# Local attention beside a recurrence: from channels on the partitions to tokens on the partitions

## The edit

The attention is turned round: tokens on the partitions, channels in the free dimension.

- K and Q come from four products each of 256 columns, with the chunk's tokens as the stationary side. The condition vector is subtracted from x beforehand, by GpSimd.
- A shift by one step is now a shift by four partitions. SyncE's queue copies keys and values within SBUF, four transfers for each quarter of the keys and four for the values, and one more each to keep the last eight rows for the next chunk.
- Biases lie along the free dimension, so they are spread over the partitions by three transfers from a small table in HBM, which ScalarE's queue writes first with 4-byte elements.
- Scores are sums over 64 channels, taken by VectorE. The softmax is on 128 partitions and 4 times 16 numbers; its exponential is (1 + tanh(z/2)) / (1 - tanh(z/2)). The matrices of ones and of spreading, and their matmuls, are gone.
- The result is turned back by eight matmuls with the identity, copied by ScalarE in three parts, and projected as before.
- The weight scaling of the two recurrences, in iteration -2, moves behind the scores of chunk 0, and the experts' units are laid on other slots.
- Chunk 1's keys and queries are no longer begun in iteration -2.

The core of the diff:

```diff
+K_SLOT, KD_SLOT, VD_SLOT = 0, 1, 2
+Q_SLOT, QB_SLOT = 4, 5
+PROD_SLOT, SCORE_SLOT = 6, 7
+MAX_SLOT, EXP_SLOT, ALPHA_SLOT = 15, 16, 17
+APPLY_SLOT, SUM_SLOT, TURN_SLOT = 18, 19, 20
+KEEP_TURNED = {24: 0, 26: 1, 28: 2}
+TURN_PARTS = ((0, 4), (4, 6), (6, 8))
+OUT_SLOTS = {25: (0,), 27: (1,), 28: (2,), 29: (3,), 30: (4, 5), 31: (6, 7)}
+X0_SLOT, NOW_SLOT, BASE0_SLOT = 0, 27, 28
+FIRST_VD_SLOT = 8
+W_TILE_SLOT, AV_SLOT = 8, 9
...
 BESIDE_LSTM = Experts([(layer, n) for layer in (W1, W2) for n in range(NET)],
-                      [1] * 10 + [0] * 5 + [1] + [3] * 3 + [2] * 5 + [1] * 2 + [2, 1, 1] * 2)
+                      [0, 1] * 4 + [3, 2, 1, 1, 2, 1, 2] + [3, 2, 3, 2, 3] + [2, 1, 2, 1, 2] + [1, 0, 1, 0, 1, 0, 0])
...
+            def shift_keys(c, u):
+                a = unit(u)
+                sp.wait_ge(kd_ready, UNITS * c + u + 1)
+                if u == 0:
+                    if c == 0:
+                        sp.wait_ge(tail_ready, 2)
+                    need(sp, prod_ready, CB * c)
+                    need(sp, k_tail, 16 * c)
+                if c == NCHUNK - 1:
+                    sp.dma_start(kd3[P - B:P, 2, a], kd_edge[:, a]).then_inc(k_shift[u], 16)
+                sp.dma_start(kd3[B:P, 1, a], kd3[0:P - B, 2, a]).then_inc(k_shift[u], 16)
+                sp.dma_start(kd3[2 * B:P, 0, a], kd3[0:P - 2 * B, 2, a]).then_inc(k_shift[u], 16)
+                sp.dma_start(kd3[0:B, 1, a], kd_tail[B:2 * B, a]).then_inc(k_shift[u], 16)
+                sp.dma_start(kd3[0:2 * B, 0, a], kd_tail[:, a]).then_inc(k_shift[u], 16)
+            def keep_key_tail(c):
+                if c == 0:
+                    sp.wait_ge(edge_kept, 1)
+                for u in range(UNITS):
+                    sp.wait_ge(k_shift[u], 64 * (c + 1))
+                sp.dma_start(kd_tail[:], kd3[P - 2 * B:P, 2, :]).then_inc(k_tail, 16)
+            def shift_values(c):
+                sp.wait_ge(vd_ready, UNITS * (c + 1))
+                need(sp, term_ready, CB * c)
+                need(sp, v_tail, 16 * c)
+                if c == NCHUNK - 1:
+                    sp.dma_start(vd3[P - B:P, 2, :], vd_edge[:]).then_inc(v_shift, 16)
+                sp.dma_start(vd3[B:P, 1, :], vd3[0:P - B, 2, :]).then_inc(v_shift, 16)
+                sp.dma_start(vd3[2 * B:P, 0, :], vd3[0:P - 2 * B, 2, :]).then_inc(v_shift, 16)
+                sp.dma_start(vd3[0:B, 1, :], vd_tail[B:2 * B, :]).then_inc(v_shift, 16)
+                sp.dma_start(vd3[0:2 * B, 0, :], vd_tail[:]).then_inc(v_shift, 16)
...
+                    shift_keys(c, u)
+                if c < NCHUNK - 1:
+                    keep_key_tail(c)
+                shift_values(c)
+                if c < NCHUNK - 1:
+                    keep_value_tail(c)
             sp.wait_ge(combined, EXPERTS * B)
             sp.dma_start(out[:, :, 0:T_LAST], acc[:, :, 0:T_LAST]).then_inc(out_done, 16)
...
-            def project_kq(c, cb):
-                back = 1 if early(c) and c == 0 else 0
-                need(pe, k_ready, CB * c + cb - back)
-                if cb == 0 and not early(c):
+            def keys(c, u):
+                if u == 0:
+                    pe.wait_ge(now_ready, c + 1)
+                    need(pe, turned_ready, 3 * c)
+                elif u == 1:
                     need(pe, x0_ready, c)
-                pe.matmul(k_ps(c, cb), wk_s[:, cb * P:(cb + 1) * P], cols(x_in, CHUNK * c, HALO),
-                          start=True, stop=True).then_inc(k_done, 1)
-                if isinstance(c, int) and c == 0 and cb == 0:
-                    pe.wait_ge(in_q, 16 * 2)
-                need(pe, q_ready, CB * c + cb - back)
-                if cb == 0 and not early(c):
-                    need(pe, term_ready, CB * c)
-                pe.matmul(q_ps(c, cb), wq_s[:, cb * P:(cb + 1) * P], cols(x_in, CHUNK * c + B, CHUNK),
-                          start=True, stop=True).then_inc(q_done, 1)
-            def scores(c, cb):
+                else:
+                    pe.wait_ge(kd_ready, UNITS * c + u - 1)
+                pe.matmul(unit_ps(u), xc_now[:], wk_s[:, unit(u)], start=True,
+                          stop=True).then_inc(k_done, 1)
+            def queries(c, u):
+                if isinstance(c, int) and c == 0 and u == 0:
+                    pe.wait_ge(in_q, 16)
+                if u < 2:
+                    pe.wait_ge(kd_ready, UNITS * c + u + 3)
+                else:
+                    pe.wait_ge(q_ready, UNITS * c + u - 1)
+                pe.matmul(unit_ps(u), x_now[:], wq_s[:, unit(u)], start=True,
+                          stop=True).then_inc(q_done, 1)
+            def turn(c, cb):
+                beside = not (isinstance(c, int) and c <= 2)
                 if cb == 0:
-                    if early(c):
-                        need(pe, shifted_ready, 2 * c)
-                        if c == 0:
-                            pe.wait_ge(akv_ready, 1)
-                    else:
-                        pe.wait_ge(k_ready, CB * c + CB)
-                pe.wait_ge(prod_ready, CB * c + cb + 1)
-                pe.matmul(score_ps(c), ones_head_s[:, cb, :], prod[:, cb % NPROD, :, :], start=(cb == 0),
-                          stop=(cb == CB - 1)).then_inc(score_done, 1)
-            def spread_weights(c, cb):
+                    pe.wait_ge(q_ready, UNITS * c + 3)
+                    if beside:
+                        pe.wait_ge(y_ready, NET * (c - 3) + 2)
+                if cb == TURN_PARTS[1][0] and beside:
+                    pe.wait_ge(gel_ready, NET * HB * (c - 2))
+                if cb == TURN_PARTS[2][0]:
+                    pe.wait_ge(turned_ready, 3 * c + 1)
+                pe.wait_ge(att_ready, CB * c + cb + 1)
+                pe.matmul(turn_ps(cb), att[:, cb, :], identity_s[:], start=True, stop=True,
+                          skip_group_check=True).then_inc(turn_done, 1)
+            def project_out(c, cb):
                 if cb == 0:
-                    pe.wait_ge(low_ready, c + 1)
-                    pe.wait_ge(high_ready, c + 1)
-                    pe.wait_ge(q_ready, CB * c + CB)
+                    pe.wait_ge(q_ready, UNITS * c + 4)
                     if isinstance(c, int) and c == 0:
-                        pe.wait_ge(spread_ready, 1)
-                else:
-                    need(pe, term_ready, CB * c + cb - 1)
-                    if cb == 1 and not (isinstance(c, int) and c < NCHUNK and c <= 2):
-                        pe.wait_ge(gel_ready, NET * HB * (c - 2))
-                    if isinstance(c, int) and c == 0 and cb == 1:
-                        pe.wait_ge(av_out_ready, 1)
-                rows_used = PART_ROW + HEADS
-                pe.matmul(spread_ps(c, cb), spread_s[0:rows_used, cb, :], alpha_parts[0:rows_used, :, :],
-                          start=True, stop=True).then_inc(spread_done, 1)
...
-            def project_out(c, cb):
-                pe.wait_ge(att_ready, CB * c + cb + 1)
-                pe.matmul(proj_ps, wo_s[:, cb, :], att[:, cb % NATT, :], start=(cb == 0),
+                        pe.wait_ge(in_wo, 16)
+                    if not (isinstance(c, int) and c <= 2):
+                        pe.wait_ge(y_ready, NET * (c - 3) + 4)
+                pe.wait_ge(turned_ready, 3 * c + turned_part(cb) + 1)
+                pe.matmul(proj_ps, wo_s[:, cb, :], att_t[:, cb, :], start=(cb == 0),
                           stop=(cb == CB - 1)).then_inc(proj_done, 1)
...
-            act.wait_ge(in_k, 16 * 2)
+            act.dma_start(value_rows, bass.AP(tensor=cond_vecs.tensor, offset=cond_vecs.offset,
+                                              ap=[[1, NVAL], [NVEC, P]]),
+                          allow_slow_non_contiguous=True).then_inc(rows_kept, 16)
+            act.wait_ge(rows_kept, 16)
+            for n, (dst, landed) in enumerate(((bias_k, in_bias_k), (bias_q, in_bias_q), (bias_v, in_bias_v))):
+                first = (V_BK, V_BQ, V_BV)[n]
+                act.dma_start(dst[:], bass.AP(tensor=value_rows.tensor, offset=value_rows.offset + first * P,
+                                              ap=[[0, P], [1, CH]])).then_inc(landed, 16)
+            act.wait_ge(in_cond, 16)
...
-            def query(c, cb):
-                act.wait_ge(q_done, CB * c + cb + 1)
-                if cb == 0:
+            def keep_keys(c, u):
+                act.wait_ge(k_done, UNITS * c + u + 1)
+                if u == 0:
                     need(act, prod_ready, CB * c)
-                act.activation(q_s[:, cb, :], q_ps(c, cb), ACT.Identity, bias=vec[:, V_BQ + cb:V_BQ + cb + 1]).then_inc(q_ready, 1)
+                    need(act, k_tail, 16 * c)
+                need(act, k_shift[u], 64 * c)
+                act.activation(kd3[:, 2, unit(u)], unit_ps(u), ACT.Identity).then_inc(kd_ready, 1)
             def exponent(c):
-                act.wait_ge(shifted_ready, 2 * c + 2)
-                need(act, alpha_ready, c)
```

(185 more changed lines are left out.)

226 lines of the change are left out of this document (115 added, 111 removed).

## What the kernel has to compute

```python
x = x + attention(x, cond)         # L0, 16 heads of 64, on x of shape (4, 256, 128)
x = x + tanh_recurrence(x, cond)   # L1: h = tanh(x_t @ Wx + b + h @ Wh), 256 steps
x = x + lstm(x, cond)              # L2: 4 gates of 128, 256 steps
x = x + gated_experts(x, cond)     # L3: 4 experts of 128 -> 512 -> 128, top 2, and a shared one

def attention(x, ax):
    q = (x @ WQ_w + WQ_b).reshape(Bx, Lx, nh, d)
    k = (x @ WK_w + WK_b).reshape(Bx, Lx, nh, d)
    ak = (ax @ WK_w + WK_b).reshape(Bx, 1, nh, d)
    av = (ax @ WV_w + WV_b).reshape(Bx, 1, nh, d)
    pad_k = jnp.pad(k, ((0, 0), (1, 1), (0, 0), (0, 0)))
    k_shift = jnp.stack([pad_k[:, t:Lx + t] for t in range(3)], axis=3)
    akb = jnp.broadcast_to(ak, (Bx, Lx, nh, d))[:, :, :, None, :]
    avb = jnp.broadcast_to(av, (Bx, Lx, nh, d))[:, :, :, None, :]
    K = jnp.concatenate([akb, k_shift], axis=3)
    V = jnp.concatenate([avb, k_shift], axis=3)
    scores = jnp.einsum('blhd,blhjd->blhj', q, K) / jnp.sqrt(jnp.float32(d))
    alphas = jax.nn.softmax(scores, axis=-1)
    att = jnp.einsum('blhj,blhjd->blhd', alphas, V).reshape(Bx, Lx, nh * d)
    return att @ WO_w + WO_b
```

## Baseline

| | |
|---|---|
| time, median of 3 runs (lowest, highest) | 615.97 us (613.77, 627.19) |
| the profiled execution | 618.61 us, span 616.8 us |
| granted TensorE clock, mean | 0.632 |
| PE busy | 522.3 us (85%) |
| PE weight loads | 404.9 us (66%) |
| DVE busy | 331.1 us (54%) |
| ACT busy | 240.8 us (39%) |
| POOL busy | 190.2 us (31%) |
| chain that ended last | PE 59%; DVE 19%; ACT 10%; issue 6% |
| DMA | 8.00 MB, nearly all in the first 31 us |

### Its profile

One profiled execution on the slowest core, in us unless ns is written; L12 is line 12 of the kernel. 1 busy time (PEld: TensorE's weight loads), 2 busy tenths in 40 slices (PEclk: granted clock), 3 DMA queues, 4 the chain that ended last, 5 costly groups with the idle time before them and its releaser, 6 DMA issues.

```text
span 616.8 us, 15682 instructions
## 1 busy us (share of the span) xinstructions
PE 522.3 (85%) x5315; PEld 404.9 (66%) x5315; DVE 331.1 (54%) x1728; ACT 240.8 (39%) x1312; POOL 190.2 (31%) x499
## 2 busy tenths in 40 slices
PE   6668699869978999799969996998979779878882
PEld 6244286457847885588558955796458667757772
DVE  2883345466546565566556654666455444443437
ACT  1111223224553364526462446244352434443344
POOL 0426645143523443243414251425124111100000
PEclk9957755555795569556965597557655555555558
DMA  7600000000000000000000000000000000000001
GB/s 236 202 1 1 2 1 2 1 2 2 2 3 1 2 2 3 2 2 0 0 0 0 0 0 0 0 1 2 2 1 2 3 1 2 3 1 2 2 0 36
DMA packets 8086, 8.00 MB, mean 13 GB/s; under 512 B 1751, under 2 KB 6492, under 8 KB 8028
## 3 DMA queue, kind: packets, MB, share of 16 engines
q1 hardware_dynamic: 8028, 7.26, 3.8%
HBM read 6.74 MB, written 0.52 MB: 12 GB/s over the span
## 4 chain that ended last, share of the span: by engine, by line
PE 59%; DVE 19%; ACT 10%; issue 6%; POOL 2%; DMA 2%; SPq 1%; DVEq 0%; ACTq 0%; POOLq 0%
PE gates_bank L521 8%; PE y_bank L564 8%; PE k_bank L466 7%; PE k_bank L489 6%; PE gates_bank L525 4%; PE k_bank L446 4%; DVE cell L1002 3%; PE h_bank L552 3%; PE y_bank L552 3%; ACT cell_bank L690 3%; DVE cell_prod L999 3%; PE gates_bank L505 3%; ACT cell L677 3%; DVE h_hi L1006 2%; PE q_bank L453 2%
## 5 line engine op out<-in xcount | busy, mean ns | idle before, releaser
L521 PEld LDWEIGHTS gates_bank<-h_hi,wl_parts 128*128 128x128 f16 x2040 | 93.7, 109 | 62.7 <-DVE h_hi L1006 55.2
L765 POOL TENSOR_TENSOR r_lo<-r_full,r_hi 128x4 f16<-128x4 f32 x256 | 52.0, 203 | 237.1 <-ACT r_full L668 236.7
L999 DVE SCALAR_TENSOR_TENSOR cell_prod<-cell 128x8 f32<-128x8 f32 x256 | 46.7, 183 | 145.6 <-ACT cell L677 143.4
L521 PE MATMUL gates_bank<-h_hi,wl_parts 128*128 128x4 f16 x2040 | 97.0, 169 | 27.2 <-DVE h_hi L1006 26.2
L677 ACT ACTIVATE cell<-gates_bank 128x16 f32<-128x16 f32 x256 | 47.2, 185 | 138.2 <-PE gates_bank L525 134.1
L564 PE MATMUL y_bank<-gel,fw_s 128*128 128x128 f32 x280 | 86.3, 448 | 0.7 <-ACT gel L650 0.2
L690 ACT ACTIVATE cell_bank<-cell 128x4 f32<-128x4 f32 x256 | 45.4, 177 | 87.6 <-DVE cell L1002 87.4
L1006 DVE SCALAR_TENSOR_TENSOR h_hi<-cell,cell_bank 128x4 f16<-128x4 f32 x256 | 40.4, 158 | 63.7 <-ACT cell_bank L690 63.7
L717 POOL TENSOR_TENSOR prod<-q_s,kd_s 128x384 f32<-128x384 f32 x64 | 64.0, 1003 | 25.7 <-ACT q_s L638 15.8
L564 PEld LDWEIGHTS y_bank<-gel,fw_s 128*128 128x128 f32 x280 | 68.3, 325 | 5.2 <-ACT y_all L660 1.6
L552 PE MATMUL y_bank<-x,fw_s 128*128 128x128 f32 x160 | 47.3, 390 | 22.1 <-ACT gel L650 21.8
(11 more groups left out here) (183 smaller groups left out, 929.3 us busy)
## 6 DMA issues: line engine op xcount, KB each, us to landing
fw_s<-in_fw SPq DMA_DIRECT2D x10, 256.0 KB
x_in<-in_xT SPq DMA_DIRECT2D x1, 512.0 KB, 3.5
wk_s<-in_wk SPq DMA_DIRECT2D x1, 512.0 KB, 4.3
wv_s<-in_wv SPq DMA_DIRECT2D x1, 512.0 KB, 5.9
wq_s<-in_wq SPq DMA_DIRECT2D x1, 512.0 KB, 5.6
spread_f<-in_spread SPq DMA_DIRECT2D x1, 512.0 KB
wo_s<-in_wo SPq DMA_DIRECT2D x1, 512.0 KB, 6.3
out_y<-acc SPq DMA_DIRECT2D x1, 448.0 KB, 3.3
```

The costliest lines, as they stand in the source:

```text
L521: pe.matmul(gates_ps[half][:, gate, col, :], wl_parts[:, part, gate * P:(gate + 1) * P], h_hi[:], start=False, stop=False, skip_group_chec ...
L999: dve.scalar_tensor_tensor(cell_prod[:], cell[:, 0:2, :], 1.0, cell[:, 3:5, :], ALU.add, ALU.mult).then_inc(cell_prod_ready, 1)
```

## Forecast, written ahead of the run

The prediction took the chain of 256 LSTM steps to bound the kernel. From 616 us it took 28 us for cheaper attention over six iterations and added 10 us for a later start: 598 us, between 577 and 618.

## Measured

New time over old: 1.088, so slower.

The changed kernel takes 669.04 us (median of 4, 662.61 to 671.77), against 614.87 us before (median of 4, one run more than in the table above): slower, ratio 1.088, 95% interval 1.078 to 1.098. The forecast was 598 us, at most 618.

The account below looks back on a forecast made before the run.

Parts of the forecast that it names:

- The LSTM's steps bound the kernel: Whole kernel: the chain of 256 LSTM steps, 88.3 to 588.4 us; iterations about 65.2 us with attention, 54.5 without.
- Attention beside the LSTM gets cheaper by 4.7 us an iteration: Six iterations with attention: each falls from 65.2 to about 60.5 us, 28 us over all six.
- The table loads: ScalarE, inside the LSTM's chain: loses the exponent's table load, 1.3 us, and one as long back to the gelu.
- The saving of 5 to 7 us of TensorE's time an iteration: TensorE, iterations with attention: score matmuls (6.6 us) and weight spreading (about 4) go, eight turns come; net 5 to 7 us.
- The transfers have slots of slack: Transfers beside the LSTM in the steady part: several slots of slack, so they cost nothing there.
- The LSTM starts 10 us later: Start: shifts queued behind weight loads, 1.5 MB more for bias tiles, later weight scaling; LSTM starts at about 98 us.
- case of a slower kernel: Start and steady part: LSTM starts at 115 us, clock stays at 0.5, only 2 us an iteration won; about 630 us.

## Afterwards

### Why the prediction was wrong

The forecast was 598 us, between 577 and 618. The changed kernel takes 669.0 us, 54 more than the kernel before.

**The main cause of the slower time is the start, and in it the copy of 3,072 four-byte elements from HBM to HBM.** With the table laid out by the host instead, the changed kernel took 633.0 us instead of 669.0, and the LSTM started at 121.7 us instead of 159.6. Added alone to the kernel before, with nothing but the end of the program waiting for it, the copy made 615.8 us into 647.2. It works through the other loads, for which SyncE's queue waits: a load of 512 KB that took 5.9 us took 22.9 us beside it there, and 32.2 us in the changed kernel. ScalarE's wait for it is not the cost: with that wait moved behind the first keys the kernel still took 666.6 us.

The Trainium skill, "DMA: Bandwidth & Descriptors", section "Rules for kernel authors", says that a strided or non-contiguous last dimension turns into one descriptor per element. The trace agrees: with the copy alone on ScalarE's queue, that queue shows 3,084 packets for 0.01 MB, for 3,072 elements. The same page, section "Issuing engines are not separate DMA queues", says that transfers issued by different engines run on the same 16 DMA engines and interleave. The loads of SyncE's queue agree with it: beside the copy a MB took 292 us of one engine instead of 53. Why tiny packets of one queue hold up those of another so much is not shown.

**The second cause is the transfers within SBUF, at the start.** Leaving them out as well (each token then reads all three keys and values from its own row) brought the LSTM's start from 121.7 to 94.2 us and the time from 633.0 to 598.7, in one run. Of these 34.3 us, 27.5 are the start and 6.0 the steps of the LSTM. Chunks 0 and 1 have no LSTM to hide behind. Their shifts are issued one after another by one queue (most 0.64 to 0.9 us each, 16 a chunk for the keys), behind all weight loads, and are then awaited: 5 us for the keys and 9.3 us for the values of chunk 0.

Now the steps of the prediction.

1. *The LSTM's steps bound the kernel, and an iteration costs about 65 us with attention and 54.5 without.* Right as a mean. The last two iterations still take (640.6 - 532.6) / 2 = 54.0 us. The mean of 65 hid iterations from 61.0 us (the first) to 70.9 (the last with attention).
2. *Attention beside the LSTM gets cheaper by 4.7 us an iteration, 28 us in all.* Right in direction, too large: the steps went from 500.1 to 481.0 us, and from 494.5 in a profile of the kernel before that had only the copy added at its start. The two terms came out differently.
   - The table loads were priced at 2.6 us an iteration. With Exp put back in the kernel with the host's table, an iteration took 2.2 us more and the steps 490.5 us instead of 479.4. That term was about right.
   - The saving of 5 to 7 us of TensorE's time an iteration did not appear. It is busy 58.8 us in a window of iteration 3 before and after. The score matmuls went, but the granted clock fell from 0.68 to 0.50, and what stayed became slower: an untouched matmul of the experts went from 340 to 466 ns. All that is not the exponential is worth 1.1 to 1.3 us an iteration. The prediction priced the removed work by its rows and let the rest keep its length; it named a low clock only in its case of a slower kernel.
   - What the low clock costs is seen in the attention of the kernel before: the same 158 matmuls in eight steps took 18.96 us at 0.55, nearly all of it at 1.2 GHz, and in the profile with the copy added 13.32 us at 1.00, which is 2.4 GHz. In iteration 0, where no gelu runs and so no table changes, and where the clock was 0.50 before and 0.52 after, the 32 steps went from 59.3 to 54.8 us and TensorE's busy time from 51.7 to 42.3. Both fit that the saved work pays and that the lower clock took it back elsewhere. No run held the clock, and none shows that the removed matmuls are why it fell, so this is argued, not shown.
3. *The transfers have slots of slack and cost nothing beside the LSTM.* Right for five of six iterations, which get no shorter when the transfers are left out. Wrong for the last, where GpSimd waits between the steps for the transfers of chunk 7: 68.2 us with them and 61.1 without.
4. *The LSTM starts 10 us later, at 98 us.* This is the step that failed. The start came at 159.6 us. Of the 71.3 us, with the causes taken out in this order, 37.9 are the four-byte copy (159.6 to 121.7), 27.5 the transfers within SBUF (121.7 to 94.2) and 5.9 all else, with the 1.5 MB of bias tiles, which still load there, and the weight scaling behind the softmax among it. The prediction had named the copy and the shifts behind the loads, but priced all the start as one lump, without a duration for any part. The copy had no price of its own, though the number of its elements was in the diff, 24 times 128. Nor had the landings, though chunk 0 awaits two in a row, keys and values, and chunk 1 two more.
5. *In the worst case the LSTM starts at 115 us, the clock stays at 0.5, only 2 us an iteration are won, and the time is 630 us.* Its direction came true and so did its clock; iterations 1 to 4 won 3.3 us each, and its start was still 45 us too early. Without the four-byte copy it would have been close, 121.7 us and 633.0 us.

Without the copy and without the transfers the kernel took 598.7 us, with the LSTM's start at 94.2 us and 473.4 us for the steps. So the forecast is about that of a kernel whose transfers are nearly free. That it meets the number is in part luck, as TensorE's saving in it did not come.

The Trainium skill, "ScalarE: Activation LUTs", section "What ACT_TABLE_LOAD costs", gives 1283 ns for the load, and 2.66 us for each switch with its drain. The trace has the same 1.28 us, but the Exp starts 0.02 us after its load ends and the next load right behind it, and the first load starts 0.01 us after the instruction ahead of it: no drain shows. The two loads with the Exp took 2.85 us, and the slot grew by 1.85: without them ScalarE had sat idle 0.92 us before its tanh there. So two switches cost about 2 us here, where twice the page's figure would be an estimate of 5.3; the measurement decides.

### What to carry to other kernels

Price a transfer by its elements as well as by its bytes, and ask what else is loading while it runs: 3,072 elements of four bytes cost nearly 50 us of slow DMA for the loads beside them, where a table laid out by the host took none of it. A change that moves work to a hidden place must be priced again where nothing hides it: what six chunks do beside a recurrence in 55 to 69 us each, the first two do in the open, with issues and landings on the path. And TensorE work that is taken out of a stretch in which the granted clock was high should be priced twice, once with the rest of the matmuls at their present length and once with them at the lower level; here the traces fit the second.

### What the runs showed of the hardware that was not expected

- Packets of a queue are stretched by tiny packets of another: 45 ns a packet alone (mean 0.85 KB), 642 ns beside the four-byte copy (mean 2.2 KB), 5.5 times as long by bytes, while the copy's own packets take only 4.9% of the engines' time. The rate fell from 219 to 37 GB/s.
- An issue of a transfer within SBUF holds SyncE's queue longer than that of a load: 0.64 to 0.86 us for most, up to 1.8 us for the small ones of the values, against 0.43 us for a 512 KB load (though one load of 256 KB took 1.10).
- TensorE's granted clock fell from 0.68 to 0.50 in an iteration in which it was busy for 58.8 of 62 us, against 58.8 of 65 before.
- The same eight steps of attention and LSTM took 18.96 us in one profile, at a granted clock of 0.55, and 13.32 us in another, at 1.00.
